# Feed-forward stages of a one-core macaron block: order of normalising, weight splitting and gating changed

### Which function is being tuned?

```python
x = x + 0.5 * ffn(layernorm(x))
x = x + attention(layernorm(x))        # latents of width 384 + 128 + 64, 32 heads, causal
x = x + 0.5 * ffn(layernorm(x))

def ffn(x):                            # x: [2048 tokens, 1024]
    logits = x @ router_w.T + router_b                 # 8 experts
    topv, topi = top_k(softmax(logits), 2)
    gates = topv / sum(topv)                           # w: [N, 8], zero but for the two chosen
    h = einsum('nd,erd->ner', x, A)                    # rank 16 for each expert
    return einsum('ner,eor->no', h * w[:, :, None], Bm) * (8.0 / 16)
```

### Which lines change?

In each feed-forward stage ScalarE's order is changed: a tile is normalised directly after the copy of h, ahead of the split of the tile that TensorE is then turning (all of stage 0; the first five tiles of the others). The splits of the down weights (bm) move from the first to the fourth tile on ScalarE, and behind the eighth normalisation on GpSimd; in stage 0 the chunks of the latent weights move to later tiles, and TensorE waits for them chunk by chunk. A fourth tile of x for pair 1 is loaded ahead, into the buffer that the down weights are read into. The latents' products of one k are done half by half, each half with its own semaphore. The gates take 11 linked VectorE operations for 13, one of them a predicated copy.

```diff
     U0 = [0, 2 * NT, 5 * NT]
     LAT = [True, True, False]
-    NPRE = 3
+    NPRE = 4
     def lat_pair(s):
...
         def pre(t):
-            return [xpre[:, :], pos_tab[:, :, :].rearrange("p a n -> p (a n)"), stage(S1 - D, D)][t]
+            return [xpre[:, :], pos_tab[:, :, :].rearrange("p a n -> p (a n)"), stage(S1 - D, D), s_bm][t]
         def x_of(s, i):
...
-        GATE_STEPS = 13
+        GATE_STEPS = 11
...
             if not LAT[s]:
                 return []
-            at = [{1: (0,), 2: (1, 2), 5: (3, 4), 6: (5, 6, 7)},
+            at = [{1: (0,), 2: (1,), 4: (2,), 5: (3,), 6: (4,), 7: (5, 6, 7)},
                   {5: (0,), 6: (1,), 7: (2,), 9: (3,), 10: (4,), 11: (5,), 13: (6,), 14: (7,)}][s]
             return [s * KD + k for k in at.get(i, ())]
...
             load_x(1, NT + 2)
             load_lat(KD + 2)
+            sp.wait_ge(bm_hi, 2)
+            sp.wait_ge(bm_lo, 2)
+            load_x(1, NT + 3)
             for t in range(NT):
                 store(1, t)
...
                     pe.wait_ge(xt_lo, u + 1)
                     if n:
-                        pe.wait_ge(z_read, 2 * n)
+                        pe.wait_ge(z_read, 2 * n - 1)
                 b = u % 2
                 for k in range(k0, k1):
-                    for c, (xp, wp) in enumerate(((0, 0), (0, 1), (1, 0))):
-                        for half in range(2):
+                    if n % NT == 0:
+                        pe.wait_ge(wl_hi, n // NT * KD + k + 1)
+                        pe.wait_ge(wl_lo, n // NT * KD + k + 1)
+                    for half in range(2):
+                        if n and k == 0 and half == 1:
+                            pe.wait_ge(z_read, 2 * n)
+                        for c, (xp, wp) in enumerate(((0, 0), (0, 1), (1, 0))):
                             last = nc.tensor.matmul(bzs[half], xnT[:, b, xp, k * P:(k + 1) * P],
                                                     w_lat[:, wp, k, half * ZH:(half + 1) * ZH],
                                                     start=(k == 0 and c == 0), stop=(k == KD - 1 and c == 2))
+                        if k == KD - 1 and half == 0:
+                            last.then_inc(zk_half, 1)
                 if k1 == KD:
                     last.then_inc(zk_done, 1)
...
                 n, u = p * NT + j, U0[s] + NF[s] + j
                 if j == 0:
-                    pe.wait_ge(wl_hi, (p + 1) * KD)
-                    pe.wait_ge(wl_lo, (p + 1) * KD)
                     pe.wait_ge(h_read, F0[s] + NF[s])
...
             def keep_latents(n):
-                act.wait_ge(zk_done, n + 1)
+                act.wait_ge(zk_half, n + 1)
+                if n == NT:
+                    act.wait_ge(ffn_added, F0[1] + NT + NPRE)
                 if n:
                     act.wait_ge(zck_ready, n)
                 for half in range(2):
+                    if half:
+                        act.wait_ge(zk_done, n + 1)
                     hi(zr[:, half * ZH:(half + 1) * ZH], bzs[half]).then_inc(z_read, 1)
...
                     norm_lat(s, 0)
                 keep_h(F0[s] + i)
+                if s == 0 and i + 3 < NF[s]:
+                    norm_ffn(s, i + 3)
                 if i + 2 < NF[s]:
                     turned_ffn(s, i + 2)
...
                 if LAT[s] and i == NF[s] - 1:
                     turned_lat(s, 0)
-                if i == 0:
+                if i == 3:
                     split_bm(s)
-                if i + 3 < NF[s]:
+                if s and i + 3 < NF[s]:
                     norm_ffn(s, i + 3)
                 if LAT[s] and i == NF[s] - 1:
...
                 for i in range(5):
                     keep_h(F0[s] + i)
+                    norm_ffn(s, i + 3)
                     turned_ffn(s, i + 2)
                     if i == 3:
                         gates((F0[s] + i) // HT)
-                    norm_ffn(s, i + 3)
-                    if i == 0:
+                    if i == 3:
                         split_bm(s)
...
             def gates(c, stage_):
-                first = (0, 3, 8, GATE_STEPS)
+                first = (0, 3, 7, GATE_STEPS)
                 step = [first[stage_]]
                 base = c * GATE_STEPS
...
                     before = tri[:, :, :].rearrange("p (a e) f -> p a e f", a=1).to_broadcast([P, HT, E, E])
                     link(V.tensor_tensor(cmp[:, 0], other, mine, ALU.is_gt))
-                    link(V.tensor_tensor(cmp[:, 1], other, mine, ALU.is_equal))
-                    link(V.tensor_tensor(cmp[:, 1], cmp[:, 1], before, ALU.mult))
-                    link(V.tensor_tensor(cmp[:, 0], cmp[:, 0], cmp[:, 1], ALU.add))
+                    link(V.tensor_tensor(cmp[:, 1], other, mine, ALU.is_ge))
+                    link(V.copy_predicated(cmp[:, 0], before.bitcast(mybir.dt.uint32), cmp[:, 1]))
                     link(V.tensor_reduce(rank[:, ts], cmp[:, 0], AX_X, ALU.add))
                 if stage_ == 2:
...
                     link(V.tensor_reduce(total, gate, AX_X, ALU.add))
                     link(V.reciprocal(scale, total))
-                    link(V.tensor_scalar(scale, scale, FFN_SCALE, None, ALU.mult))
-                    link(V.tensor_tensor(gate, gate, per_tile(scale), ALU.mult))
+                    link(V.scalar_tensor_tensor(gate, gate, FFN_SCALE, per_tile(scale), ALU.mult, ALU.mult))
                     if c:
...
                     for j in range(1, 3):
                         ln_lat(s, j)
-                if i == 0:
+                if i == 3:
                     split_bm(s)
+                if s == 0 and i == NF[0] - 1:
+                    ln_lat(0, 1)
                 for n in lat_at(s, i):
                     if s == 0 and n == KD - 1:
-                        ln_lat(0, 0)
+                        ln_lat(0, 2)
                     lat_weights(n)
-                if s == 0 and i == NF[0] - 1:
-                    ln_lat(0, 1)
-                    ln_lat(0, 2)
+                if s == 0 and i == NF[0] - 2:
+                    ln_lat(0, 0)
             def lat_step(s, j):
...
                 for i in range(NT):
                     ln_ffn(s, i)
-                    if i == 3:
-                        split_bm(s)
                     if i >= 3:
                         add_h(F0[s] + i - 3)
+                    if i == NT - 1:
+                        split_bm(s)
                 if s == 1:
                     ln_ffn(s, NT)
```

More of the change, by code:

```diff
@@ L290, in build_macaron @@
         stored = [sem(f"stored{t}") for t in range(NT)]
+        zk_half = sem("zk_half")
         zk_done = sem("zk_done")
```

### Where does the old version spend its time?

How to read it: one execution, slowest core, us unless ns; L and a number is a source line. 1 busy time by engine, 2 the same in 40 slices (tenths; PEclk the granted TensorE clock), 3 DMA queues, 4 the chain that set the end, 5 groups by cost and what they waited for, 6 DMA issues and landing times. The chain is left out here.

```text
span 2291.1 us, 39603 instructions
## 1 busy us (share of the span) xinstructions
PE 2237.4 (98%) x12188; PEld 1901.7 (83%) x12188; DVE 1568.3 (68%) x3555; ACT 933.3 (41%) x2313; POOL 578.7 (25%) x642
## 2 busy tenths in 40 slices
PE   7989999999999999999999999999999999999998
PEld 6978888888888888888788978888888888888887
DVE  6666666766666666668787666666666666666677
ACT  5543333443334333343365433333333333333333
POOL 5222222122221222212153322222222222222212
PEclk9999999999999999999999999999999999999999
DMA  4024333323233333333422133322333333333221
GB/s 168 6 67 116 111 110 103 107 80 94 76 102 109 109 111 111 102 120 107 140 82 92 38 81 82 81 80 79 80 81 81 81 81 81 81 81 81 78 70 74
DMA packets 217434, 207.11 MB, mean 90 GB/s; under 512 B 144288, under 2 KB 172832, under 8 KB 215328
## 3 DMA queue, kind: packets, MB, share of 16 engines
q1 hardware_dynamic: 196928, 162.32, 25.4%
q10 hardware_dynamic: 20448, 44.04, 5.7%
HBM read 101.45 MB, written 54.53 MB: 68 GB/s over the span
## 5 line engine op out<-in xcount | busy, mean ns | idle before, releaser
L751 PE MATMUL ps<-arena 128*128 128x512 f32 x3264 | 878.2, 405 | 8.1 <-DVE xacc L1726 5.5
L1622 DVE TENSOR_TENSOR arena<-ps,arena 128x512 fp32r<-128x512 f32 (+2 forms) x920 | 536.6, 599 | 460.8 <-ACT arena L1258 460.5
L1258 ACT ACTIVATE arena<-ps 128x512 fp32r<-128x512 f32 (+2 forms) x920 | 469.7, 527 | 801.9 <-PE ps L751 431.5
L751 PEld LDWEIGHTS ps<-arena 128*128 128x128 f32 x3264 | 579.3, 189 | 119.0 <-issue 10.0
L751 PE MATMUL ps<-zT,arena 128*128 128x512 f32 (+1 forms) x1746 | 439.5, 395 | 2.3 <-DVE ropeT L1622 1.7
L1972 DVE TENSOR_TENSOR xacc<-ps,xacc 128x512 f32<-128x512 f32 x512 | 351.6, 687 | 74.6 <-PE ps L751 66.2
L1515 ACT ACTIVATE stage<-ps,negmax 128x128 f32<-128x128 f32 (+6 forms) x512 | 259.8, 508 | 346.9 <-DVE negmax L1950 343.0
L751 PEld LDWEIGHTS ps<-zT,arena 128*128 128x128 f32 x1746 | 322.1, 188 | 75.1 <-issue 2.1
L751 PE MATMUL ps<-keyT,arena 128*128 128x128 f32 (+6 forms) x1536 | 326.8, 321 | 5.3 <-ACT stage L1515 3.3
L2200 POOL TENSOR_TENSOR stage<-stage,pos_tab 128x512 f32<-128x512 f32 (+1 forms) x66 | 83.1, 1259 | 982.6 <-ACT stage L1258 956.1
L751 PEld LDWEIGHTS ps<-keyT,arena 128*128 128x128 f32 x1536 | 256.9, 189 | 55.2 <-issue 17.3
(11 more groups left out here) (97 smaller groups left out, 1611.5 us busy)
## 6 DMA issues: line engine op xcount, KB each, us to landing
kept_out<-arena SPq DMA_DIRECT2D x16, 2048.0 KB, 6.3
arena<-arena SPq DMA_DIRECT2D x248, 128.0 KB, 3.0
arena<-kept_out ACTq DMA_DIRECT2D x30, 1024.0 KB, 5.8
stage<-in_wo SPq DMA_DIRECT2D x16, 1024.0 KB, 6.1
stage<-stage SPq DMA_DIRECT2D x248, 64.0 KB, 2.0
kept_q<-arena SPq DMA_DIRECT2D x16, 768.0 KB, 7.6
arena<-kept_q ACTq DMA_DIRECT2D x32, 384.0 KB, 3.5
out<-xacc SPq DMA_DIRECT2D x15, 512.0 KB, 2.7
```

The costliest lines, as they stand in the source:

```text
L751: last = nc.tensor.matmul(dst, w, m, start=start and n == 0, stop=stop and n == len(passes) - 1, skip_group_check=skip)
L1258: return nc.scalar.activation(dst, src, ACT.Copy)
L1622: return nc.vector.tensor_tensor(dst, src, part.bitcast(F32), ALU.subtract)
```

### How long did it take before?

| | before |
|---|---|
| median of 3 runs | 2289.35 us (2286.82 to 2289.65) |
| profiled execution, its own time | 2292.89 us |
| its span in the profile, first to last instruction | 2291.1 us |
| TensorE busy (PE) | 2237.4 us, 98% |
| VectorE busy (DVE) | 1568.3 us, 68% |
| ScalarE busy (ACT) | 933.3 us, 41% |
| GpSimd busy (POOL) | 578.7 us, 25% |
| mean granted TensorE clock | 0.997 of full |

### What happened to the run time?

Change in run time: -0.25%.

The new kernel takes 2285.53 us (median of 14 runs, 2281.75 to 2288.63), the kernel before on the same chip 2291.8 us (14 runs): ratio 0.9975, 95% interval 0.9968 to 0.9983, or about 5.7 us less. The number lies in the stated range. The account behind it does not hold, as the experiments show.

What follows compares the result with a forecast made beforehand. TensorE was taken to bound the kernel, its feed-forward idle time being winnable. Terms of 7 + 1 + 1 = 9 us, less 1.5 us, gave 7.5 us: 2282 us, range 2276 to 2288.5, with chance 0.68 of over 0.2% faster.

Steps and rivals of the forecast that it cites:

- about half of the 16.1 us back, some 7 us: Feed-forward stages: normalising ahead of the split fills ScalarE's idle time and shortens TensorE's 16.1 us of waits by some 7.
- 1.5 us for waits that return at VectorE: Taken off the 9 us sum, for removed waits that come back at VectorE, leaving 7.5 us.
- 1 us of 2.7: Latents: copying half by half wins 1 us of the 2.7 us wait for ScalarE's copy of the previous ones.
- about 1 us: Gates: 0.6 us less in each of eight chains, only partly on TensorE's path, so about 1 us won.
- counted as nothing: Later weight splits and the fourth tile free ScalarE at stage starts, but their waits may move to the latents: 0 us.
- the other side: Delayed weight splits and the later split of the turned tile become TensorE's new waits, giving back 9 us: 2290 us.

Runs made afterwards that it cites:

- the first four experiments: ScalarE's order alone on the kernel before (1.0036); the new kernel with the old order (0.9954), GpSimd's subtraction held back (0.9958), or down weights split as before (0.9980).

### Why was the prediction right, and its account wrong?

**The main cause.** The prediction put 7 of its 9 us (7.5 after 1.5 us taken off) on ScalarE's new order, normalising a tile ahead of the split of the turned one, and 1 us on the latents. It was the other way round. Of the parts tried alone on the kernel before, only the latents' products done half by half made it faster beyond the interval: 2285.86 against 2290.15 us, ratio 0.9978 (0.9968 to 0.9988), 4.3 us by the medians and 5.0 by the ratio. The new order alone made it slower by 0.36% (0.23 to 0.48), about 8 us. In the company of the other parts the order still costs: with it the new kernel has the ratio 0.9975 (0.9968 to 0.9983), without it 0.9954 (0.9940 to 0.9967), so about 4.8 us are lost by it. The measured 5.7 us are the 10.5 us that the other parts win together, less these 4.8. That the total came out near the forecast is luck: two terms of wrong size, one of them of wrong sign, made up for each other.

**The order, "about half of the 16.1 us back, some 7 us": the step that failed.** The wait it aimed at, for tiles that ScalarE has not yet normalised, went, even from 16.1 to 2.2 us in the new kernel. The step from a wait removed to time won did not hold, for two reasons.

- The wait moved on. With tiles ready sooner, TensorE comes sooner to the turn of h, the transposes of the gated h, and waits there for the gates, 8.0 us in all where it had been 1.7; the prediction had taken off 1.5 us for waits that return at VectorE. The gates also came later, for GpSimd's subtraction for the down weights had been moved beside them: operations of 0.42 to 0.45 us took 2.50 and 2.51 us, about as long as the subtraction. With the subtraction held back until the gates' product was written, the copy took 0.45 us again, the wait to turn h fell to 0.8 us and the kernel took 2281.17 us (0.9958, 0.9944 to 0.9971). The interval overlaps that of the new kernel a little, so it is the trace rather than the time that settles this. The collision is not enough by itself: with the old order in the new kernel it is there in all three stages too (2.34 to 2.46 us), but TensorE comes later and waits 2.3 us to turn h.
- Short waits became long ones, and the clock fell. In the new kernel the waits for normalised tiles and for the turn of h add up to 10.2 us with the new order (2.2 + 8.0) and with the old one (7.9 + 2.3): the order moved this idle time and won none of it. With the new order most of it lies in three waits of 2.4 to 2.9 us, and at each of them the granted clock goes to its lower level for 6.8 us, 23.9 us in all at half clock against 10.2 before; TensorE was busy 2239.6 us for the matmuls that had taken 2237.4. With the old order in the new kernel, no such stretch lies in the second and third feed-forward stage, 6.8 us in all are at half clock, and TensorE is busy 2235.4 us. Of the 7.4 us between these two profiled executions 4.2 are busy time and 3.2 idle time elsewhere, most of it ahead of the products that make h (5.4 against 2.9 us). Over all runs the mean granted clock is 0.994 to 0.997 with the new order and 0.998 to 0.999 with the old one.

With the down weights split where they were before, the order fails in another way: ScalarE asks for the statistics before it splits the turned tile, and these stand behind GpSimd's 2.39 us subtraction, so that ScalarE idles for 4.20 us in one piece (the order alone, on the kernel before). So the order costs at either place of that split: with the other parts the kernel has 0.9975 and 0.9980 with it, and without it 0.9954 (later splits) and 0.9961 (all splits as before); the intervals of 0.9980 and 0.9961 overlap a little. The later splits won nothing measurable alone either (0.9993, 0.9984 to 1.0002). Even with the subtraction behind the gates, the new order (0.9958) is no better than the old one (0.9954).

**The latents, "1 us of 2.7": the term was too small.** The waits ahead of the latents' products, as the profile lists them, were summed as if they were the cost. A wait listed with 0.35 us moved the next products by 0.59 us, since the products otherwise begin 0.03 us behind the start of the transpose ahead of them. By the start of matmuls of the same number, the kernel with the halves alone gains 2.5 us in the second latents and 1.9 in the first, 4.4 of the 5.2 us by which that execution is ahead near its end. The mechanism, that ScalarE's copy of one half is hidden under the products of the other, was right.

**The gates, "about 1 us": not found.** The gates in 11 operations alone measured 0.9999 (0.9990 to 1.0008). The wait to turn h went from the trace, 1.7 us, while that for normalised tiles rose from 16.1 to 17.4. The forecast 1 us lies inside the interval, so it is neither shown nor excluded.

**Later weight splits and the fourth tile of x, counted as nothing.** Alone they measured 0.9993 (0.9984 to 1.0002) and 0.9992 (0.9983 to 1.0001), some 1.7 us each if anything. The worry that the later splits turn into new waits was right, though it was kept for the other side: the subtraction beside the gates is that wait, and with the new order it took back some 3.9 of 9.6 us (by the ratios 0.9958 without it and 0.9975 with it).

**What stays open.** The five parts alone add up to about no gain (+8.2 - 1.6 - 5.0 - 1.8 - 0.2 = -0.4 us by the ratios), the whole to -5.7 us. About 1.9 us of the difference lie among the latents, the tile and the gates (-7.0 added up, -8.9 in one kernel, 0.9961), no more than the intervals leave open. About 3.4 lie between the order and the later splits: +6.6 added up, +3.2 where both are added to those three (0.9975 against 0.9961). The two ways of failing told above would make them cost less together than apart; the pair was not run by itself, so this is not shown. Nor did any run hold the clock while the waits changed: that the clock makes up the 4.2 us of busy time rests on the profiled executions and the mean clocks, and a pause of 2.34 us in the kernel before brought no half clock.

### What carries over to other kernels?

Before you move work to where an engine is idle, look at what the engines beside it do then: an operation of VectorE that reads two SBUF operands can last as long as the one of GpSimd beside it (here 2.51 us for 0.45), and an engine that asks early for an input can keep a later consumer waiting. A wait that is removed counts only as far as TensorE does not meet it again at the next join, and many waits of half a microsecond can be cheaper than one of 2.5, where the clock falls behind the long one. Test the parts of a change one by one even where the sum came out as forecast.

### What did the runs show of the hardware?

- VectorE's operations with two SBUF operands (128x256, 0.42 to 0.46 us by themselves; 128x32, 0.19 us) lasted 2.34 to 2.51 us beside a GpSimd subtraction of 2.39 to 2.57 us in the new kernel with either order, and ended at most 0.31 us after it. With the subtraction behind the gates it took 2.36 us, and VectorE's operation with one operand in PSUM (128x1024) beside it 1.21 to 1.22 us, as elsewhere. The Trainium skill, page "SBUF — State Buffer", section "Who interferes with whom", has a rule for this: a VectorE instruction with two SBUF inputs contends with a GpSimd instruction that reads SBUF, and the ports that they share are an exclusive lock. The trace agrees, with 2.51 us for 0.45, and shows it for the predicated copy too.
- The granted clock of TensorE fell to half for 6.8 us after stretches in which TensorE still worked, with pauses: 4.59 us busy in 7.70, the longest pause 2.66 us. It did not fall in the same place with 5.80 us busy in 7.60 and pauses of at most 1.13 us. A long pause does not always bring it: in the kernel before, 4.69 us busy in 7.80 with a pause of 2.34 us were followed by the full clock.

```profile
26.00:33.80 7.80, 4.69 (x38) 4.17 (x36) 4.59 (x9) 5.56 (x9) 6.59 (x13) 1.00 0.42 113
33.80:40.60 6.80, 5.91 (x48) 5.55 (x49) 5.41 (x14) 4.88 (x8) 1.24 (x3) 1.00 0.01 3
```

- The clock also tells one execution of the same kernel from another: beside the first four experiments the kernel before took 2286.5 to 2290.2 us in runs with a mean granted clock of 0.999, and 2292.9 and 2295.4 us in those with 0.996.
